# Latent attention's scores for the maxima: one call for four heads in place of two pairs

## The chip, the cores and the metric

The kernel runs on one core of a Trainium2 chip. The metric is the device time of one execution in microseconds (us); lower is better. The engines of the core work side by side, each on its own queue in program order, and wait for one another at semaphores: TensorE (PE, with its weight loads PEld), VectorE (DVE), ScalarE (ACT), GpSimd (POOL) and SyncE (SP), which only starts transfers here.

## What is computed

The network has two layers on a tensor of 8 batches x 256 tokens x 128 features: a log-sparse attention, a mixture of experts, an attention over Plücker lines, and last an attention through a latent vector with a second mixture of experts. Each part is followed by a normalisation. The change lies in the latent attention:

```python
q = (h @ Wq).reshape(B, S, HEADS, hd)
c = h @ Wdkv
k = (c @ Wuk).reshape(B, S, HEADS, hd)
v = (c @ Wuv).reshape(B, S, HEADS, hd)
scores = jnp.einsum('bqhd,bkhd->bhqk', q, k) / jnp.sqrt(jnp.asarray(hd, h.dtype))
scores = jnp.where(causal, scores, jnp.asarray(-1000000000.0, h.dtype))
a = jax.nn.softmax(scores, axis=-1)
out = jnp.einsum('bhqk,bkhd->bqhd', a, v).reshape(B, S, D)
```

with 16 heads of 8 features, 256 tokens and 8 batches.

## The kernel before, in words

**Two passes over the scores.** The softmax needs each query's maximum. For batch b the kernel first computes the scores with queries on the partitions (`query_scores`), and VectorE takes their maxima along the keys (`maxima`). The maxima are then turned and negated, and a second pass computes the scores with keys on the partitions (`key_scores`, att=1), adds the negative maxima by one more product (L1377), and ScalarE takes the exponentials (`probabilities`, L643). GpSimd sets what lies beyond the diagonal to zero (`causal`, L501), and `attend` (L1392) multiplies by the values and by ones.

**Heads in groups.** The 16 heads of a batch are worked in four steps r = 0 to 3 of four heads g = 0 to 3. The operands of head g lie in the tile `packs` on partitions 32g to 32g+31, so that a product of head g takes 32 rows of TensorE's array. Its scores go to PSUM bank 2+g. Both passes and both halves of them share these four banks.

**What one call of `query_scores(b, r)` issues.** The code works a pair of heads (0, 1), then a pair (2, 3). For each pair: a product of 128 keys for each head (first tile of queries), a product of 256 keys for each head (second tile), and then for each head a product of 128 rows that adds the causal mask, `future_bf`, onto the diagonal blocks (L1450). The last mask of a pair raises `ms_scores`. Ahead of a pair the code waits for its own banks: at r = 0 and 2 for the exponentials of that pair of an earlier `key_scores` (`exp_done`), and at r > 0 for VectorE's reading of the maxima of that pair at r-1 (`max_read`).

**Who reads.** `maxima(b, r)` on VectorE takes, for each pair, a reduction over 128 keys (L1061) and one over 256 keys (L1062), and raises `max_read`. After r = 3, `split_maxima` (L1068 to L1071) forms what TensorE turns in `turn_maxima` (L1459).

**Order.** The function `pipelined` issues the steps of each engine in a hand-written list, with an offset in batches for each. In one turn of the loop, which has scores for the maxima of batch j+2, probabilities of batch j+1 and the end of batch j, TensorE goes: `key_scores` 0, output product (L1402), `key_scores` 1, `pack` 0 (L1353, L1354), `attend` 0, `pack` 1, `key_scores` 2, transposes of the sum (L1170), **`query_scores` 0**, `attend` 1, **`query_scores` 1**, `pack` 2, `key_scores` 3, transposes of the rows (L1179), `attend` 2, router (L1466), **`query_scores` 2**, `pack` 3, `latent` (L1421, L1422), **`query_scores` 3**, `from_latent` (L1427, L1429), `attend` 3, `turn_maxima`. The first two batches have their scores in the part before the loop, where there is less other work. VectorE goes: division (L1047, L1050), residual sum (L777), maxima 0, moments of the layer norm (L788 to L799), maxima 1, normalised rows (L812), router logits (L1076), maxima 2, maxima 3, split maxima, low parts (L1040). ScalarE goes: exponentials 0 and 1, packs out 0 and 1 (L655), exponentials 2, packs out 2, exponentials 3, `hidden_out` (L686 to L688), packs out 3, `latent_out` (L669), `v_out_latent` (L673), `high_parts` (L650), `max_out` (L680, L681).

Of the kernel before, what the change touches and what calls it, by code (L numbers as in the profile page):

```python
# [16 lines left out]
P = 128  # L17
B, L, D = 8, 256, 128
TILES = L // P
# [148 lines left out]
def build(nc, d_x, d_wa, d_w1, d_w2, d_cols, d_rows, d_b2, d_wl, d_watt, d_wkv, d_w3, d_w4, d_const, const_at, d_out):  # L168
    with ExitStack() as ctx:
        places = {}  # L170

        def sb(name, shape, dt=F32):
            places[name] = -(-nc.sbuf_base // 32) * 32
            return ctx.enter_context(nc.sbuf_tensor(name, shape, dt))
# [72 lines left out]
        g = {n: sb("g_" + n, [P, NT, E]) for n in "c eq cand first second rest w over less".split()}  # L247
# [24 lines left out]
        packs = sb("packs", [P, 4, 2, L], F32R)  # L272
# [18 lines left out]
        ident_bf = sb("ident_bf", [P, P], BF16)  # L291
        future_bf = sb("future_bf", [P, P], BF16)
# [3 lines left out]
        bank = [psum[:, i, :] for i in range(8)]  # L296
# [5 lines left out]
        def sems(names):  # L302
            return [sem(n) for n in names.split()]
# [21 lines left out]
        s_ready, exp_done, masked, av_done, inv_ready, on_ready, hscale_ready, ht_ready, attention_loaded, attention_setup = sems(  # L325
            "s_ready exp_done masked av_done inv_ready on_ready hscale_ready ht_ready attention_loaded attention_setup")
# [772 lines left out]
        def _(pe):  # L1099
# [133 lines left out]
            for t in range(NT - 1):  # L1233
                last = pe.matmul(ps_rank[:, t + 1:, :], ones[:, :],
                                 tie[:, t:t + 1, :].to_broadcast([P, NT - 1 - t, E]),
                                 start=False, stop=(t == NT - 2))
# [196 lines left out]
            def query_scores(b, r):  # L1433


                n = B + b
                pe.wait_ge(*((rep_out_odd, 2 * n + (r + 1) // 2) if r % 2 else (rep_out_even, 2 * n + r // 2 + 1)))
                for pair in range(2):
                    if r in (0, 2):
                        pe.wait_ge(exp_done, 8 * (n - 1) + r + pair + 7)  # L1440
                    if r > 0:
                        pe.wait_ge(max_read, 8 * b + 2 * r + pair - 1)
                    both = (2 * pair, 2 * pair + 1)
                    for t, (c0, keys) in enumerate(((0, P), (P, L))):
                        for g in both:
                            q, k = (packs[32 * g:32 * g + 32, r, side, :] for side in range(2))
                            pe.matmul(bank[2 + g][:, c0:c0 + keys], q[:, t * P:(t + 1) * P], k[:, 0:keys],  # L1447
                                      start=(t == 0), stop=False, skip_group_check=True)
                    for g in both:
                        last = pe.matmul(bank[2 + g].rearrange("p (t x) -> p t x", t=TILES)[:, :, 0:P], ident_bf[:, :],  # L1450
                                         future_bf[:, None, :].to_broadcast([P, TILES, P]), start=False, stop=True,
                                         skip_group_check=True)
                    last.then_inc(ms_scores, 1)

            def turn_maxima(b):
                pe.wait_ge(split_max, b + 1)
# [20 lines left out]
            def pack_1(r):  # L1477
                return (lambda b: pack(b, r, 1), 2)

            pipelined(pe, [key_scores_1(0), (of_layer(attention_output, 1), 0), key_scores_1(1), pack_1(0), attend_1(0),  # L1480
                           pack_1(1), key_scores_1(2), (of_layer(turn_sum, 3), 0), (bind(query_scores, 0), 2), attend_1(1),
                           (bind(query_scores, 1), 2), pack_1(2), key_scores_1(3), (of_layer(turn_rows, 3), 0),
                           attend_1(2), (router_1, 0), (bind(query_scores, 2), 2), pack_1(3), (latent, 3),
                           (bind(query_scores, 3), 2), (from_latent, 3), attend_1(3), (turn_maxima, 2)])

# [60 lines left out]
```

## Time and profile before

| | |
|---|---|
| runs of the kernel | median 910.95 us of 3 (906.39 to 911.66) |
| the profiled execution's own time | 909.51 us |
| its span, first to last instruction | 907.8 us |
| mean granted TensorE clock, share of full speed | 0.892 |
| busy over the span | PE 717.9 us (79%), PEld 529.7, DVE 535.2 (59%), ACT 365.7 (40%), POOL 243.1 |
| latent attention's scores for the maxima, first to last | 560.1 to 756 us of the span |

Busy times are unions of the instructions' spans on an engine. The ends of matrix products are modelled, and products overlap in the array; so the starts tell more than the durations. Idle time in square brackets stands before a row, with what released it.

### The profile page before, as it was taken

The page shows a single profiled execution, that of the slowest core. Times are in us where ns is not written, and L with a number is a line of the kernel's source. Part 1 is how long each engine was busy: PE and PEld are TensorE (multiplying, and loading weights), DVE is VectorE, ACT ScalarE, POOL GpSimd, SP SyncE. Part 2 cuts the span into 40 slices and gives each one's busy share as a digit, 9 for nine tenths or more (in the row PEclk, how much of TensorE's full clock was granted, in tenths as well). Part 3 has the DMA queues.
Part 4 walks back from the last instruction along what each step waited for, and adds up shares of the span by engine and source line. Part 5 has one row for each costly group of instructions (what it writes and reads, how often), then busy time and mean ns, then how long its engine had stood idle before and what let it go on. Part 6 is the DMA issues. An engine that isn't in the chain of part 4 may idle for free.

```text
span 907.8 us, 15386 instructions
## 1 busy us (share of the span) xinstructions
PE 717.9 (79%) x5491; PEld 529.7 (58%) x5491; DVE 535.2 (59%) x1123; ACT 365.7 (40%) x584; POOL 243.1 (27%) x407
## 2 busy tenths in 40 slices
PE   3699998383899993776766666999998998399995
PEld 2688886362677762554444443565655555177774
DVE  0267765877478884555555523345544553478886
ACT  1111211152577660544344431334444444166663
POOL 6243531332000002344444335122333234000000
PEclk9689999697899997889899985679999999699998
DMA  8400000000000004000000000000000000000000
GB/s 287 178 1 0 0 1 0 1 0 0 1 1 0 1 1 185 1 1 2 0 0 0 0 1 1 1 2 1 2 0 0 0 1 2 0 1 7 12 6 24
DMA packets 6222, 16.40 MB, mean 18 GB/s; under 512 B 1360, under 2 KB 4256, under 8 KB 5024
## 3 DMA queue, kind: packets, MB, share of 16 engines
q1 hardware_dynamic: 4736, 7.98, 2.6%
q0 software_dynamic: 1440, 7.80, 2.4%
q8 instruction: 29, 0.48, 0.2%
q14 instruction: 17, 0.14, 0.0%
HBM read 14.80 MB, written 1.05 MB: 17 GB/s over the span
## 4 chain that ended last, share of the span: by engine, by line
issue 36%; PE 33%; DVE 21%; POOL 5%; ACT 4%; DVEq 1%; DMA 0%; POOLq 0%; ACTq 0%; SPq 0%
PE psum L1392 5%; PE psum L1120 4%; PE psum L1353 3%; PE psum L1447 2%; PE psum L1154 2%; ACT probs L643 2%; PE psum L1354 2%; PE psum L1450 2%; DVE head_max L1062 2%; DVE sum_inv L1047 2%; PE psum L1372 1%; DVE reach_part L903 1%; POOL hscale L444 1%; PE psum L1402 1%; POOL rstd L436 1%
## 5 line engine op out<-in xcount | busy, mean ns | idle before, releaser
L436 POOL TENSOR_TENSOR rstd<-var,half 128x2 f32<-128x2 f32 x40 | 27.8, 695 | 362.1 <-DVE var L802 325.0
L501 POOL TENSOR_SCALAR_AFFINE_SELECT probs<-probs 128x512 f32<-128x512 f32 x128 | 78.7, 639 | 157.6 <-ACT probs L643 157.6
L643 ACT ACTIVATE probs<-psum 128x768 f32<-128x768 f32 x128 | 97.4, 809 | 41.9 <-PE psum L1372 25.7
L957 DVE TENSOR_TENSOR h_gated<-h_act,psum 128x1024 f32<-128x1024 f32 x64 | 78.0, 1219 | 35.3 <-ACT h_act L607 20.4
L1392 PE MATMUL psum<-probs,v_masked 128*32 128x256 f32 (+1 forms) x1024 | 75.4, 357 | 12.0 <-POOL probs L501 11.8
L964 DVE TENSOR_TENSOR h_lo<-h_gated,h_hi 128x1024 fp32r<-128x1024 f32 x64 | 78.1, 1220 | 2.0 <-ACT h_hi L616 1.9
L616 ACT ACTIVATE h_hi<-h_gated 128x1024 fp32r<-128x1024 f32 x64 | 68.0, 1063 | 21.8 <-PE psum L1279 20.7
L655 ACT ACTIVATE packs<-psum 128x512 fp32r<-128x512 f32 x64 | 37.8, 598 | 91.1 <-PE psum L1354 90.9
L1392 PE MATMUL psum<-probs,ones_head 128*32 128x256 f32 (+1 forms) x1024 | 74.2, 349 | 0.0
L1061 DVE TENSOR_REDUCE head_max<-psum 128x2 f32<-128x256 f32 x64 | 27.0, 421 | 75.1 <-PE psum L1450 75.1
L426 POOL TENSOR_TENSOR prod<-qt,kt 128x256 f32<-128x256 f32 (+8 forms) x72 | 47.7, 697 | 33.7 <-PE psum L1120 26.7
L1277 PE MATMUL psum<-h_hi,down_hi 128*128 128x512 f32 x128 | 51.5, 402 | 5.1 <-DVE h_lo L964 5.1
L1353 PE MATMUL psum<-qk_hi,rep 128*128 128x256 f32 x128 | 46.8, 380 | 7.5 <-DVE qk_lo L1040 3.1
L1260 PE MATMUL psum<-x_hi,up_hi 128*128 128x512 f32 x128 | 51.7, 404 | 0.0
L1392 PEld LDWEIGHTS psum<-probs,v_masked 128*32 128x32 f32 x1024 | 30.6, 112 | 35.4 <-POOL probs L501 15.2
L1262 PE MATMUL psum<-x_hi,up_lo 128*128 128x512 f32 x128 | 51.2, 400 | 0.0
L1279 PE MATMUL psum<-h_hi,down_lo 128*128 128x512 f32 x128 | 50.2, 392 | 0.0
L1278 PE MATMUL psum<-h_lo,down_hi 128*128 128x512 f32 x128 | 50.2, 392 | 0.0
L1154 PE MATMUL psum<-yt,wa 128*128 128x256 f32 x160 | 45.9, 413 | 0.5 <-DVE yt L761 0.5
L1120 PEld LDWEIGHTS psum<-head_sum,prod 128*128 128x128 f32 x288 | 40.4, 221 | 9.3 <-POOL prod L426 8.7
L1120 PE MATMUL psum<-head_sum,prod 128*128 128x16 f32 x288 | 39.4, 281 | 8.0 <-POOL prod L426 8.0
L607 ACT ACTIVATE h_act<-psum,cols 128x512 f32<-128x512 f32 x64 | 40.5, 688 | 12.5 <-PE psum L1262 12.5
(255 smaller groups left out, 1599.5 us busy)
## 6 DMA issues: line engine op xcount, KB each, us to landing
rep<-d_const POOLq DMA_DIRECT2D x1, 2048.0 KB, 8.4
up_hi<-d_w POOLq DMA_DIRECT2D x2, 1024.0 KB, 7.6
down_hi<-d_w POOLq DMA_DIRECT2D x2, 1024.0 KB, 9.5
w_up<-d_w SPq DMA_DIRECT2D x1, 1280.0 KB, 9.8
w_down<-d_w SPq DMA_DIRECT2D x1, 1280.0 KB, 12.3
w_up<-d_w SPq DMA_DIRECT2D x1, 1024.0 KB, 4.8
w_down<-d_w SPq DMA_DIRECT2D x1, 1024.0 KB, 6.9
d_out<-xn SPq DMA_DIRECT2D x8, 128.0 KB, 1.8
```

The lines of the kernel that those rows point to most:

```text
L501: last = pool.affine_select(out=blocks, in_=blocks, compare_op=ALU.is_ge, fill=0.0, base=0, pattern=[[0, 4], [1, P]], channel_multiplier=-1)
L616: act.activation(h_hi[:, u % 2, :, :], h_gated[:, u % 2, :, :], ACT.Copy).then_inc(h_hi_ready, 1)
L643: act.activation(probs[:, r % 2, 2 * pair:2 * pair + 2, :], psum[:, 2 + 2 * pair:4 + 2 * pair, 0:3 * P], ACT.Exp, scale=(LINE_SCALE, SCALE ...
L957: dve.tensor_tensor(h_gated[:, u % 2, :, :], h_act[:, u % 2, :, :], bank[2 + u % 2][:, None, :].to_broadcast([P, HC, W]), ALU.mult).then_i ...
L964: dve.tensor_tensor(h_lo[:, u % 2, :, :], h_gated[:, u % 2, :, :], h_hi[:, u % 2, :, :].bitcast(F32), ALU.subtract).then_inc(h_lo_ready, 1)
L1120: last = pe.matmul(score[:, t, o, :], prod[:, o, t * P:(t + 1) * P], head_sum[:, :], start=True, stop=True)
L1154: last = pe.matmul(ps_o[:, 0:L], wa[:, 3, :], yt[:, o, :], start=(o == 0), stop=(o == NW - 1))
L1260: pe.matmul(out, w, hi, start=True, stop=False)
L1262: last = pe.matmul(out, w_rest, hi, start=False, stop=True)
L1277: pe.matmul(ps_o, w, h_hi[:, u % 2, c, :], start=(layer == 1 and u == 0 and c == 0), stop=False)
L1353: pe.matmul(out, rep[:, 2 * att + side, r, 0, :], qk_hi[:, side, :], start=True, stop=False)
L1392: last = pe.matmul(out[32 * g:32 * g + 32, t0:L], v, p, start=(r == 0 and t == 0), stop=(r == 3 and t == 1))
```

## The change

`query_scores` issues one group for all four heads in place of two groups for pairs: four products of 128 keys, four of 256 keys, then four masks. The two waits ahead of the first pair and the two ahead of the second become one each, for the later of the two values, and stand ahead of everything. `ms_scores` is still raised twice, after the second and after the fourth mask. The number of products, their operands and what VectorE reads are as before.

```diff
-                for pair in range(2):
-                    if r in (0, 2):
-                        pe.wait_ge(exp_done, 8 * (n - 1) + r + pair + 7)
-                    if r > 0:
-                        pe.wait_ge(max_read, 8 * b + 2 * r + pair - 1)
-                    both = (2 * pair, 2 * pair + 1)
-                    for t, (c0, keys) in enumerate(((0, P), (P, L))):
-                        for g in both:
...
-                    for g in both:
...
-                    last.then_inc(ms_scores, 1)
+                if r in (0, 2):
+                    pe.wait_ge(exp_done, 8 * (n - 1) + r + 8)
+                if r > 0:
+                    pe.wait_ge(max_read, 8 * b + 2 * r)
+                for t, (c0, keys) in enumerate(((0, P), (P, L))):
+                    for g in range(4):
...
+                for g in range(4):
...
+                    if g % 2:
+                        last.then_inc(ms_scores, 1)
```

In the loop, on TensorE, `query_scores` 0 stands between the transposes of the sum (L1170) and `attend` 1 (L1392). Before:

```order
L1170 MATMUL psum<-ident,zt 128x128
L1447 MATMUL psum<-packs 128x128 [waits exp_done,rep_out_even]
L1447 MATMUL psum<-packs 128x128
L1447 MATMUL psum<-packs 128x256 x2
L1450 MATMUL psum<-future_bf,ident_bf 128x2x128 x2
L1447 MATMUL psum<-packs 128x128 [waits exp_done]
L1447 MATMUL psum<-packs 128x128
L1447 MATMUL psum<-packs 128x256 x2
L1450 MATMUL psum<-future_bf,ident_bf 128x2x128 x2
L1392 MATMUL psum<-probs,v_masked 32x256 [waits masked]
```

And now, where the products' line is L1445 and the masks' is L1448:

```order
L1170 MATMUL psum<-ident,zt 128x128
L1445 MATMUL psum<-packs 128x128 [waits exp_done,rep_out_even]
L1445 MATMUL psum<-packs 128x128 x3
L1445 MATMUL psum<-packs 128x256 x4
L1448 MATMUL psum<-future_bf,ident_bf 128x2x128 x4
L1392 MATMUL psum<-probs,v_masked 32x256 [waits masked]
```

The second wait for `exp_done` has moved ahead of the first product, and the array goes from products to masks once, not twice.

Also on TensorE in the loop, the end of `query_scores` 1, `pack` 2 and the start of `key_scores` 3 (L1372), which waits for `max_read` itself. Before:

```order
L1447 MATMUL psum<-packs 128x128 [waits max_read]
L1447 MATMUL psum<-packs 128x128
L1447 MATMUL psum<-packs 128x256 x2
L1450 MATMUL psum<-future_bf,ident_bf 128x2x128 x2
L1353 MATMUL psum<-qk_hi,rep 128x256 [waits rep_out_even,lo_ready]
L1354 MATMUL psum<-qk_lo,rep 128x256
L1353 MATMUL psum<-qk_hi,rep 128x256
L1354 MATMUL psum<-qk_lo,rep 128x256
L1372 MATMUL psum<-packs 128x256 [waits max_read,exp_done,rep_out_odd]
```

And now, from the start of `query_scores` 1:

```order
L1445 MATMUL psum<-packs 128x128 [waits max_read,rep_out_odd]
L1445 MATMUL psum<-packs 128x128 x3
L1445 MATMUL psum<-packs 128x256 x4
L1448 MATMUL psum<-future_bf,ident_bf 128x2x128 x4
L1353 MATMUL psum<-qk_hi,rep 128x256 [waits rep_out_even,lo_ready]
L1354 MATMUL psum<-qk_lo,rep 128x256
L1353 MATMUL psum<-qk_hi,rep 128x256
L1354 MATMUL psum<-qk_lo,rep 128x256
L1372 MATMUL psum<-packs 128x256 [waits max_read,exp_done,rep_out_odd]
```

Here the wait for VectorE's second pair of maxima has moved ahead of the whole call; what follows it is in the same order as before.

## Rows read from the trace of the kernel before

**Rows 1.** Busy time by window: the window, its length, each engine (instructions), clock, DMA.

```profile
core 0: us, PE busy (x) PEld busy (x) DVE busy (x) ACT busy (x) POOL busy (x), PEclk, DMA share, GB/s
560.00:580.00 20.00, 18.07 (x93) 11.15 (x92) 9.25 (x20) 5.54 (x11) 0.89 (x2) 0.59 0.00 0
655.00:705.00 50.00, 45.27 (x506) 29.31 (x506) 24.16 (x61) 22.21 (x39) 14.93 (x26) 0.93 0.00 0
705.00:755.00 50.00, 45.09 (x526) 29.27 (x525) 26.32 (x65) 22.76 (x41) 14.93 (x26) 1.00 0.00 0
```

**Rows 2.** Timeline, TensorE, calls 0 and 1: start, length, what, count, [idle before].

```profile
640.31 0.50 PE L1447 MATMUL psum<-packs 32*128 32x128 f32 x4 [0.30 <-ACT probs L643]
640.74 0.39 PE L1450 MATMUL psum<-future_bf,ident_bf 128*128 128x256 bf16 x2
640.86 0.27 PE L1450 MATMUL psum<-future_bf,ident_bf 128*128 128x256 bf16 x1
641.06 0.49 PE L1447 MATMUL psum<-packs 32*128 32x128 f32 x4
641.81 0.66 PE L1392 MATMUL psum<-probs,v_masked 128*32 128x256 f32 x8
643.28 0.49 PE L1447 MATMUL psum<-packs 32*128 32x128 f32 x4
```

**Rows 3.** Timeline, TensorE: `key_scores` on four heads together, and on two.

```profile
634.98 0.47 PE L1372 MATMUL psum<-packs 32*128 32x256 f32 x8
646.21 0.45 PE L1372 MATMUL psum<-packs 32*128 32x256 f32 x4 [0.26 <-DVE head_max L1062]
```

**Rows 4.** Timeline, ScalarE and VectorE around calls 0 and 1.

```profile
639.44 1.51 ACT L643 ACTIVATE probs<-psum 128x768 f32<-128x768 f32 x2
641.16 0.42 DVE L1061 TENSOR_REDUCE head_max<-psum 128x2 f32<-128x256 f32 x1 [5.38 <-PE psum L1450]
643.03 0.49 DVE L788 BATCH_NORM_STATS2 stats<-psum 128x6 f32<-128x128 f32 x2
644.20 0.43 DVE L1061 TENSOR_REDUCE head_max<-psum 128x2 f32<-128x256 f32 x1
646.07 0.60 DVE L812 TENSOR_SCALAR hn<-psum,rstd 128x128 f32<-128x128 f32 x2
```

**Rows 5.** Timeline around calls 2 and 3 and the end of the turn.

```profile
649.41 0.49 PE L1447 MATMUL psum<-packs 32*128 32x128 f32 x4
650.27 0.43 DVE L1061 TENSOR_REDUCE head_max<-psum 128x2 f32<-128x256 f32 x1 [0.45 <-PE psum L1450]
651.54 0.68 DVE L1062 TENSOR_REDUCE head_max<-psum 128x2 f32<-128x512 f32 x1
652.38 0.49 PE L1447 MATMUL psum<-packs 32*128 32x128 f32 x4
655.53 0.19 DVE L1071 TENSOR_TENSOR max_split<-head_neg,max_split 128x32 fp32r<-128x32 f32 x1
656.08 0.69 DVE L1040 TENSOR_TENSOR qk_lo<-psum,qk_hi 128x512 fp32r<-128x512 f32 x1 [0.35 <-ACT qk_hi L650]
656.69 1.75 DVE L1047 RECIPROCAL sum_inv<-psum 128x256 f32<-128x256 f32 x1
```

**Rows 6.** Timeline of batch 7's call 3, behind the loop.

```profile
752.74 0.43 DVE L1061 TENSOR_REDUCE head_max<-psum 128x2 f32<-128x256 f32 x1 [0.57 <-PE psum L1450]
754.60 0.49 PE L1447 MATMUL psum<-packs 32*128 32x128 f32 x4 [0.69 <-ACT packs L655]
```

**Rows 7.** Timeline, TensorE, batch 0's first call, at the lower clock.

```profile
560.07 0.79 PE L1447 MATMUL psum<-packs 32*128 32x128 f32 x4
560.80 0.60 PE L1450 MATMUL psum<-future_bf,ident_bf 128*128 128x256 bf16 x2
560.99 0.42 PE L1450 MATMUL psum<-future_bf,ident_bf 128*128 128x256 bf16 x1
561.33 0.79 PE L1447 MATMUL psum<-packs 32*128 32x128 f32 x4
```

More of the change, by code:

```diff
@@ L1437, in query_scores @@
                 pe.wait_ge(*((rep_out_odd, 2 * n + (r + 1) // 2) if r % 2 else (rep_out_even, 2 * n + r // 2 + 1)))
-                for pair in range(2):
-                    if r in (0, 2):
-                        pe.wait_ge(exp_done, 8 * (n - 1) + r + pair + 7)
-                    if r > 0:
-                        pe.wait_ge(max_read, 8 * b + 2 * r + pair - 1)
-                    both = (2 * pair, 2 * pair + 1)
-                    for t, (c0, keys) in enumerate(((0, P), (P, L))):
-                        for g in both:
-                            q, k = (packs[32 * g:32 * g + 32, r, side, :] for side in range(2))
-                            pe.matmul(bank[2 + g][:, c0:c0 + keys], q[:, t * P:(t + 1) * P], k[:, 0:keys],
-                                      start=(t == 0), stop=False, skip_group_check=True)
-                    for g in both:
-                        last = pe.matmul(bank[2 + g].rearrange("p (t x) -> p t x", t=TILES)[:, :, 0:P], ident_bf[:, :],
-                                         future_bf[:, None, :].to_broadcast([P, TILES, P]), start=False, stop=True,
-                                         skip_group_check=True)
-                    last.then_inc(ms_scores, 1)
+                if r in (0, 2):
[4 more added lines that the diff above has]
+                    for g in range(4):
+                        q, k = (packs[32 * g:32 * g + 32, r, side, :] for side in range(2))
+                        pe.matmul(bank[2 + g][:, c0:c0 + keys], q[:, t * P:(t + 1) * P], k[:, 0:keys],
+                                  start=(t == 0), stop=False, skip_group_check=True)
+                for g in range(4):
+                    last = pe.matmul(bank[2 + g].rearrange("p (t x) -> p t x", t=TILES)[:, :, 0:P], ident_bf[:, :],
+                                     future_bf[:, None, :].to_broadcast([P, TILES, P]), start=False, stop=True,
+                                     skip_group_check=True)
+                    if g % 2:
+                        last.then_inc(ms_scores, 1)
             def turn_maxima(b):
```

## The prediction

> **What bounds the kernel now.** I read the busy times by window first. The scores for the maxima run from 560 to 756 us; there TensorE is busy some 90% of the time and VectorE some 50% [rows 1]. By these shares a shorter call on TensorE should help. But a share is an average, so I went through the timeline of one turn of the loop (631 to 657 us) and asked at each of the four calls what ends the wait before it and who uses its result.
>
> Four starts give the length of a call. Call 0 starts at 640.31 and its first mask at 640.74, so the products of a pair take 0.43. The second mask starts 0.12 after the first (640.86), and the next pair 0.20 after that (641.06). A pair is 0.75, and 641.81, where `attend` starts, closes a call of 1.50 us [rows 2].
>
> Who waits differs from call to call. At call 0 the releaser is ScalarE: the two exponentials of `key_scores` 2 start at 639.44 and take 1.51 together, and TensorE begins at 640.31, when the first is done [rows 2, 4]. From there VectorE is occupied without a hole: maxima 0 from 641.16, moments from 643.03, maxima 1 from 644.20, normalised rows at 646.07 [rows 4]. Two pairs of maxima take 643.03 - 641.16 = 1.87 us. `key_scores` 3 waits for them ("DVE head_max" before 646.21) [rows 3], and its exponentials and then `hidden_out` lead to the router and to call 2 at 649.41 [rows 5]. So in the front half of the turn TensorE isn't the bound; VectorE's chain from 641.16 on is. From call 2 to call 3 (649.41 to 652.38) TensorE runs on by itself [rows 5]. After call 3 the path goes over `from_latent`, ScalarE's `qk_hi` and VectorE's `qk_lo` (idle 0.35 for `qk_hi`, 656.08) to the division at 656.69, with which the next turn starts [rows 5].
>
> **A call afterwards.** That four heads can run side by side is in the trace: when both pairs of `key_scores` find their banks free, eight products take 0.47, against 0.45 for the four of one pair [rows 3]. So the products of four heads should take the 0.43 that those of two take, and the masks, each over all 128 rows of the array, still queue at 0.12. The call is 0.43 + 3 x 0.12 + 0.20 = 0.99: 0.51 less. At the lower clock the products take 0.73 (560.07 to 560.80), a mask 0.19, and the rest up to 561.33 is 0.34 [rows 7]: 1.64 in place of 2.52, 0.88 less. There are 32 calls (8 batches x 4), so if all of it reached the end the gain would be 32 x 0.51 = 16.3 us, and a little over 1 more for the calls at the lower clock.
>
> The first pair's scores are not ready earlier: the second mask, which raises the semaphore, starts 0.55 after the call's start in both kernels. VectorE sees nothing sooner, except for the second pair, for which it has no time yet, since a pair of maxima takes it 0.93.
>
> **Call 0 in the loop: later.** It now waits for both exponentials. The second ends at 639.44 + 1.51 = 640.95; with 0.06 for the signal (my estimate) the call starts at 641.01, not 640.31 [rows 2, 4]. Its first pair of scores comes 0.70 later, and so does VectorE's whole unbroken chain to 646.07, and behind it `key_scores` 3, the exponentials, `hidden_out` and call 2. TensorE itself is only 0.70 - 0.51 = 0.19 later at the end of call 0, but that helps nobody. Call 1 now waits for VectorE's second pair of call 0 (643.03 + 0.70 plus some 0.1 for the signal, against 643.28 before), and its data are still in time for VectorE, which is free at 644.90. The front costs **+0.70** a turn. The price could be 0.19, if VectorE had a hole to give; the rows show none.
>
> **Calls 2 and 3 in the loop: some back.** Call 2's end, `pack` 3 and `latent` come 0.51 earlier against its start. Call 3 would start that much earlier, but it now also waits for VectorE's second pair of call 2: the last reduction of it runs 651.54 to 652.22, so with the signal call 3 starts at about 652.29 rather than 652.38, only 0.09 sooner. Behind it `from_latent` gains 0.09 + 0.51 = 0.60, and so does `qk_hi`. But `qk_lo` is queued on VectorE behind maxima 3 and the split, which end at 655.53 + 0.19 = 655.72, less the 0.09. It starts at 655.66 instead of 656.08, and the division with it: **-0.42** a turn.
>
> A turn is 0.28 longer; for batches 2 to 6 that makes +1.4.
>
> **Batch 7**, behind the loop, pays the 0.70 too. Its call 3 waited for `packs` (idle 0.69, 754.60) [rows 6]; now VectorE's second pair, 752.74 + 1.95 = 754.69 plus the signal (1.95 as from 650.27 to 652.22), comes last: +0.17. No `from_latent` follows. Together **+0.9**.
>
> **Batches 0 and 1**, before the loop, have TensorE at the lower clock much of the time (0.59 in the first window [rows 1]) and no moments on VectorE between calls 0 and 1. In batch 0, call 1 must wait for VectorE and gives its gain back; call 2 saves up to 0.88 for all that follow; call 3's saving is hidden, since turning the maxima waits for VectorE. I take -0.7. In batch 1 the start is 0.70 later, less the 0.51; its tail gives 0.42 as above, and part of what the lower clock saves comes through. I take -0.6, with 0 and -2 as bounds. Together **-1.3**.
>
> **Sum:** +1.4 + 0.9 - 1.3 = +1.0 us. The profiled execution took 909.51, of which 907.8 is its span; the sum gives 910.5 there, and 911.95 against the median of 910.95. I predict **911.9 us**. Everything behind this stage (gates, experts) starts when it ends, and is unchanged.
>
> On the array, the row says that a pair's readers take 0.93 against 0.75 on TensorE, so faster products meet a slower reader. The Trainium skill (TensorEngine Tiling (Array Packing), "PSUM Bottleneck") has this as a rule that speaks against the change: after a speed-up by tiling, evacuating PSUM may become the bottleneck. Taken as absolute it would cancel the tail's gain as well, which is the second rival.
>
> **Rivals.**
> - *TensorE bounds after all: faster.* For it speaks the 90%. If the waits moved ahead had been satisfied anyway, all 32 calls would give 0.51: 910.95 - 16.3 = 894.6. Against it: the idle 0.30 before call 0 ends with the first exponential, so the second can't have been done. Chance 0.04.
> - *The tail gives nothing back.* If `qk_lo` or the division waited for something else that I put too early, six turns cost 0.70 each (+4.2), with batch 7's 0.17 and -1.3 before the loop: +3.1, 914.0. The row of 656.08 shows `qk_hi` as the last wait, against it. Chance 0.15. If only two heads ran side by side, each call's first scores would be some 0.2 to 0.3 later, with much the same result; it is in this chance.
> - *The clock falls more often: slower.* The change opens holes on TensorE before calls 0 and 1 in every turn. Some turns before have a stretch at 1.2 GHz: 655 to 705 was granted 0.93, 705 to 755 1.00 [rows 1]. 0.07 of 50 us is 3.5 us at half speed, two stretches, and each costs TensorE-bound work about half its length, 1.7 us. One such stretch in each of the six turns, on top of the forecast, would be 6 x 1.7 = 10.2: 922. From five of them on it is over 1% slower. The Trainium skill (TensorE: Matmul & The Clock Gate) ties the granted clock to how busy TensorE has been; by that rule the sign is right, but a hole of 0.70 in a turn of 25 us is little. Against it too: TensorE idled between and kept 1.00 from 705 to 755. Chance 0.04, and 0.06 for one to four of them (914 to 919).
>
> **How the numbers follow.** The forecast has 0.71, with its own range of +-3 us, which is less than the runs before spread (906.39 to 911.66). A measurement of this kernel can tell about 1% (9 us) from no change. Faster by over 1% is only the first rival and a part of what I can't name: 0.05. Slower by over 1% needs five stretches of the lower clock: 0.04. Within 1%: 0.91. For the range I take the forecast, the second rival and the smaller cases of the third, and the spread of the runs below: 905.5 to 917.
>
> **What would show it.** In the trace after: (1) a call takes 0.99 from its start to what follows, with eight products in one group and masks 0.12 apart; (2) before call 0 TensorE is idle some 0.70 longer, released by ScalarE's second exponential; (3) before call 1 there is a new idle stretch of some 0.35 (641.01 + 0.99 + 1.47 for `attend` is 643.47), released by VectorE's L1062; (4) the time from call 0 to call 2 stays at 9.1 us (640.31 to 649.41), since both start 0.70 later; (5) call 3 starts some 2.88 after call 2, not 2.97, released by L1062; (6) from call 3 to the division 3.98, not 4.31. The prediction is wrong if `maxima` 0 start as soon after the exponentials as before, or if the clock falls in turns where it had held.

## The result and the profile after

The changed kernel takes 920.91 us (median of 16 runs, 912.97 to 923.46), the kernel before 911.65 us (16 runs, 906.39 to 917.00). The ratio is 1.0102, with a 95% interval from 1.008 to 1.0124: some 9 us slower. Forecast were 911.9 us and a range from 905.5 to 917. A ratio counts only those runs of a kernel that lie within 1.5% of its fastest. The profiled execution took 923.12 us (span 921.4), against 909.51 (span 907.8).

The forecast for a call and for the order of waits shows up in the trace almost to the digit. This is the timeline of TensorE, ScalarE and VectorE in one turn of the changed kernel, around calls 0 and 1; products are line 1445 now and masks 1448. It answers to [rows 2, 4].

```profile
697.35 1.51 ACT L643 ACTIVATE probs<-psum 128x768 f32<-128x768 f32 x2
698.91 0.58 PE L1445 MATMUL psum<-packs 32*128 32x128 f32 x8 [1.00 <-ACT probs L643]
699.43 1.03 PE L1448 MATMUL psum<-future_bf,ident_bf 128*128 128x256 bf16 x4
700.07 0.42 DVE L1061 TENSOR_REDUCE head_max<-psum 128x2 f32<-128x256 f32 x1 [7.95 <-PE psum L1448]
700.39 1.10 PE L1392 MATMUL psum<-probs,v_masked 128*32 128x256 f32 x8
702.90 0.50 PE L1445 MATMUL psum<-packs 32*128 32x128 f32 x8
703.77 0.43 DVE L1061 TENSOR_REDUCE head_max<-psum 128x2 f32<-128x256 f32 x1 [0.60 <-PE psum L1448]
```

Call 0 starts 698.91 - 697.35 = 1.56 us after the exponentials, where it was 640.31 - 639.44 = 0.87: 0.69 later, forecast 0.70. The idle stretch before it is 1.00 in place of 0.30. But here the masks already take longer (four in 1.03, against 0.61 at the full clock), and `attend` 1 after them runs from 700.39 to 702.90, 2.51 us, against 641.81 to 643.28, 1.47. So call 1 starts 3.99 us after call 0, not the 2.97 of before. This is the lower clock. The end of the same turn answers to [rows 5]:

```profile
708.99 0.50 PE L1445 MATMUL psum<-packs 32*128 32x128 f32 x8
709.42 0.61 PE L1448 MATMUL psum<-future_bf,ident_bf 128*128 128x256 bf16 x4
711.86 0.50 PE L1445 MATMUL psum<-packs 32*128 32x128 f32 x8 [0.35 <-DVE head_max L1062]
715.01 0.19 DVE L1071 TENSOR_TENSOR max_split<-head_neg,max_split 128x32 fp32r<-128x32 f32 x1
715.12 0.68 DVE L1040 TENSOR_TENSOR qk_lo<-psum,qk_hi 128x512 fp32r<-128x512 f32 x1
715.72 1.75 DVE L1047 RECIPROCAL sum_inv<-psum 128x256 f32<-128x256 f32 x1
718.25 0.67 PE L1402 MATMUL psum<-ot,w_att 128*128 128x256 f32 x2 [0.85 <-DVE ot L1050]
```

Eight products and four masks go as forecast: masks start 0.43 after the call. Call 3 starts 2.87 after call 2 (forecast 2.88), released by VectorE's L1062, and the division 3.86 after call 3 (before 4.31, forecast 3.98). The next call 0 stands at 726.40:

```profile
726.40 0.74 PE L1445 MATMUL psum<-packs 32*128 32x128 f32 x8 [1.00 <-ACT probs L643]
```

The turn is 726.40 - 698.91 = 27.49 us. The free turns before were 24.8 (615.50 to 640.31), and the order of waits alone should have made them 25.1. The busy times by window, one for each kernel, tell where the rest went: the clock. First four stretches of the changed kernel, then the same four of the kernel before.

```profile
664.00:668.00 4.00, 3.84 (x48) 2.31 (x44) 0.42 (x1) 2.00 (x3) 2.69 (x5) 0.63 0.00 0
671.00:675.00 4.00, 3.65 (x40) 2.16 (x44) 2.54 (x8) 0.30 (x1) 0.00 (x0) 0.61 0.00 0
692.00:696.00 4.00, 3.84 (x40) 2.38 (x38) 0.13 (x1) 2.00 (x3) 2.38 (x4) 0.57 0.00 0
699.00:703.00 4.00, 4.00 (x48) 2.18 (x48) 2.76 (x9) 0.00 (x0) 0.00 (x0) 0.57 0.00 0
```

```profile
664.00:668.00 4.00, 3.45 (x45) 2.19 (x38) 0.38 (x2) 2.11 (x3) 0.33 (x1) 0.99 0.00 0
671.00:675.00 4.00, 3.74 (x52) 2.56 (x52) 2.11 (x6) 3.04 (x6) 2.37 (x5) 1.00 0.00 0
692.00:696.00 4.00, 3.44 (x54) 2.00 (x50) 1.84 (x4) 1.86 (x3) 0.00 (x0) 1.00 0.00 0
699.00:703.00 4.00, 3.64 (x50) 2.52 (x50) 0.83 (x4) 2.71 (x5) 2.13 (x4) 1.00 0.00 0
```

The clock is the third number from the end. In the changed kernel it is granted at 1.2 GHz twice in each of these turns: once behind the wait for the division (692 to 696), once at calls 0 and 1 (699 to 703). In the turns of batches 3 to 6 the second stretch begins 0.1 to 0.7 us after call 0 starts, which is just behind the idle 1.00; the first begins 1.4 to 1.9 us after the output product L1402 starts, before which TensorE idles 0.67 to 0.85. In 705 to 755 us the mean was 0.89 (before 1.00 [rows 1]), and 655 to 705 had 0.86 (before 0.93):

```profile
655.00:705.00 50.00, 42.98 (x464) 27.09 (x464) 24.46 (x60) 19.90 (x35) 12.89 (x23) 0.86 0.00 0
705.00:755.00 50.00, 43.24 (x480) 27.73 (x484) 22.36 (x54) 22.13 (x40) 13.18 (x24) 0.89 0.00 0
```

Less work was done in the same 50 us (480 products in place of 526), with more idle time between.

### The profile page after: what moved, and what is told of

Read it like the earlier page. It is cut to its first block, busy times and chain, and to the rows that moved or that the text cites. A ratio compares the mean times of both kernels' runs of the same rounds, so it can differ in the third digit from the quotient of the medians.

```text
span 921.4 us, 15362 instructions
## 1 busy us (share of the span) xinstructions
PE 717.1 (78%) x5491; PEld 529.5 (57%) x5491; DVE 535.0 (58%) x1123; ACT 365.9 (40%) x584; POOL 243.2 (26%) x407
## 4 chain that ended last, share of the span: by engine, by line
issue 35%; PE 32%; DVE 23%; POOL 5%; ACT 4%; DVEq 1%; DMA 0%; POOLq 0%; ACTq 0%; SPq 0%
PE psum L1392 6%; PE psum L1120 4%; DVE head_max L1062 3%; PE psum L1353 2%; PE psum L1154 2%; PE psum L1445 2%; DVE sum_inv L1047 2%; ACT probs L643 2%; PE psum L1448 2%; PE psum L1354 2%; DVE head_max L1061 1%; DVE reach_part L903 1%; PE psum L1372 1%; PE psum L1402 1%; POOL hscale L444 1%
## 5 line engine op out<-in xcount | busy, mean ns | idle before, releaser
L1392 PE MATMUL psum<-probs,v_masked 128*32 128x256 f32 (+1 forms) x1024 | 81.1, 382 | 12.4 <-POOL probs L501 12.3
L1392 PE MATMUL psum<-probs,ones_head 128*32 128x256 f32 (+1 forms) x1024 | 79.0, 372 | 0.0
L1392 PEld LDWEIGHTS psum<-probs,v_masked 128*32 128x32 f32 x1024 | 31.9, 118 | 39.6 <-POOL probs L501 15.1
L1392 PEld LDWEIGHTS psum<-probs,ones_head 128*32 128x32 f32 x1024 | 41.2, 125 | 13.2 <-issue 7.1
L1372 PE MATMUL psum<-packs 32*128 32x128 f32 (+1 forms) x512 | 42.1, 321 | 7.5 <-DVE head_max L1062 5.1
```

The costliest lines, as they stand in the source:

```text
L1372: last = pe.matmul(bank[2 + g][:, c0:c0 + L - t0], k[:, (c0 // L) * P:(c0 // L + 1) * P], q[:, t0:], start=(t0 == 0), stop=not att, skip_g ...
L1392: last = pe.matmul(out[32 * g:32 * g + 32, t0:L], v, p, start=(r == 0 and t == 0), stop=(r == 3 and t == 1))
```

## The experiments

All were timed in runs beside the kernel before on the same chip, except two second traces. The line numbers in an experiment's rows are its own. Two theories stood at the start. A: the hole before call 0 is the cause, by VectorE's later start and then by the clock. B: the call of four heads costs in itself.

**Calls 2 and 3 only**, calls 0 and 1 in pairs as before.

```diff
+                if r in (2, 3):
...
+                        for g in range(4):
...
+                    for g in range(4):
...
+                        if g % 2:
+                            last.then_inc(ms_scores, 1)
+                else:
+                    for pair in range(2):
...
```

> Calls 0 and 1 in pairs as before, calls 2 and 3 for four heads at once. Theory A (what costs is that call 0 starts one exponential later, which makes a hole on TensorE, and then that the clock is granted at 1.2 GHz in more stretches): neither stands here, so the front half of a turn is as before and the tail gives its 0.45 us back: 2 to 5 us faster than before, 907 to 910, with no second low stretch per turn around call 0. Theory B (the call of four heads itself costs, wherever it stands, or a shorter call leaves TensorE idle enough for the clock to fall): as slow as the changed kernel or nearly, 916 to 921.

Measured: ratio 1.001 (0.9985 to 1.0036), 911.97 us beside 910.92. B falls, since half of the calls are changed and nothing is lost. But A's gain (907 to 910) isn't there either. Its turns are very different in length. Two calls 0 in a row are 27.10 us apart, and two others 23.88, where the same turn took 24.52 before (718.20 to 742.72, also at 1.00):

```profile
637.07 0.49 PE L1464 MATMUL psum<-packs 32*128 32x128 f32 x4 [0.30 <-ACT probs L643]
664.17 0.49 PE L1464 MATMUL psum<-packs 32*128 32x128 f32 x4 [0.31 <-ACT probs L643]
...
717.08 0.49 PE L1464 MATMUL psum<-packs 32*128 32x128 f32 x4 [0.30 <-ACT probs L643]
740.96 0.49 PE L1464 MATMUL psum<-packs 32*128 32x128 f32 x4 [0.45 <-ACT probs L643]
```

```profile
655.00:705.00 50.00, 45.70 (x474) 29.37 (x475) 21.73 (x57) 20.53 (x36) 14.44 (x24) 0.86 0.00 0
```

The window from 655 to 705 had the clock at 0.86, where before had 0.93 [rows 1]. So far this says that the tail's gain is there in the short turns and eaten in the long ones; the kernels with filled holes below settle it.

**Calls 0 and 1 only**, the complement: `if r in (0, 1)` in the same diff.

> Calls 0 and 1 for four heads at once, calls 2 and 3 in pairs. Theory A: the whole loss stands here and none of the gain: at least as slow as the changed kernel, 920 to 925, with about two stretches of the lower clock in a turn. Theory B: about half of the loss, 915.

Measured: ratio 1.0145 (1.011 to 1.018), 924.66 us. The whole loss, and some more, stands in the front half, as A said.

**The waits only.** The pairs in their old order, with both waits of a call ahead of its first pair.

```diff
+                if r in (0, 2):
+                    pe.wait_ge(exp_done, 8 * (n - 1) + r + 8)
+                if r > 0:
+                    pe.wait_ge(max_read, 8 * b + 2 * r)
                 for pair in range(2):
-                    if r in (0, 2):
-                        pe.wait_ge(exp_done, 8 * (n - 1) + r + pair + 7)
-                    if r > 0:
-                        pe.wait_ge(max_read, 8 * b + 2 * r + pair - 1)
```

> The pairs and their order as before, but both waits of a call ahead of its first pair. Call 0 starts 0.70 us later and ends at its old length of 1.50. Theory A: the loss of the front half without any gain, calls 2 and 3 unchanged or slightly later: 920 to 926. Theory B (it is the grouping in fours): within 3 us of before plus 6 x 0.7 us, 912 to 916.

Measured: ratio 1.0248 (1.021 to 1.0286), 933.68 us, even above A's range. So the waits, and not the grouping, carry the loss; with the same waits, the shorter calls bring the time back from 2.5% above before to 1.0%. Both waits of every call were moved, but in the loop of its trace TensorE idles before call 0 alone (1.00, where it was 0.30) and before none of calls 1 to 3. Two of its windows:

```profile
655.00:705.00 50.00, 45.14 (x442) 28.25 (x440) 21.73 (x53) 18.28 (x33) 11.13 (x20) 0.80 0.00 0
705.00:755.00 50.00, 44.65 (x478) 29.00 (x478) 23.34 (x55) 22.66 (x40) 14.94 (x26) 0.93 0.00 0
```

The clock was at 0.80 in the first, lower than in that window of any other kernel here. A start 0.70 us later, once in a turn of 25 us, is enough for that.

**Calls 1 to 3**, with call 0 in pairs.

> Only call 0 in pairs, calls 1 to 3 for four heads at once. Theory A: call 0 starts with the first exponential again, so VectorE's maxima start as before and call 1's longer wait costs at most 0.1 us: as four23 within 2 us, 906 to 910. Theory B: 915 to 920. If a hole before call 1 matters too, it is between.

Measured: ratio 0.9973 (0.993 to 1.0017), which would be no difference. But its twelve runs went from 901.62 to 921.77, and the ratio counts only the five below 915; the median of all is 915.91, beside 910.92, which is 1.0055. Five runs point to A and the whole to B, so this kernel decides nothing between them. It shows that the same code can land 20 us apart: the pattern of the clock isn't fixed by the code in every kernel. The one execution that was traced is a long one (919.10), with a low stretch or two in each turn though call 0 started as early as before.

The next four separate the schedule from the clock: useless work on TensorE fills an idle place. The result of this work is overwritten at once. That it neither delays nor hastens the rest is seen in the turns at the full clock. Batch 6's takes 24.52 us in the kernel before (718.20 to 742.72) and 24.52 with the hole at the division filled (713.36 to 737.88); batch 3's takes 24.82 in the changed kernel with that hole filled and 24.84 with the one before call 0 filled too (641.39 to 666.23).

**The hole at the division filled, in the kernel before.** The hole is TensorE's wait for `ot` ahead of L1402.

```diff
-                pe.wait_ge(on_ready, att * B + b + 1)
-
                 pe.wait_ge(vrow_ready, att * B + upto(b + 3))
                 if att:
                     pe.wait_ge(lo_ready, B + upto(b + 3))
+                    for n in (L, P):
+                        pe.matmul(bank[0][:, 0:n], w_att[:, D:2 * D], w_att[:, 0:n], start=True, stop=True)
+                pe.wait_ge(on_ready, att * B + b + 1)
```

> The kernel before, with two useless products (256 and 128 rows, result overwritten) on TensorE ahead of its wait for the division, where it idles 0.7 to 1.0 us a turn. Theory A1 (the stretches at 1.2 GHz follow from the idle places in a turn, and cost about 1.7 us each): the three or four low stretches inside the loop become fewer: 2 to 5 us faster than before, 906 to 909. Theory A2 (where the clock falls doesn't hang on this hole): the same as before within 1 us, or up to 1 us slower.

Measured: ratio 0.9958 (0.9937 to 0.9979), 908.15 us. The kernel before becomes faster by doing more. Its window and two calls 0 in a row:

```profile
655.00:705.00 50.00, 47.08 (x544) 31.00 (x534) 26.59 (x66) 22.68 (x40) 14.99 (x26) 1.00 0.00 0
```

```profile
663.83 0.49 PE L1448 MATMUL psum<-packs 32*128 32x128 f32 x4 [0.30 <-ACT probs L643]
688.59 0.49 PE L1448 MATMUL psum<-packs 32*128 32x128 f32 x4 [0.30 <-ACT probs L643]
```

The clock holds (1.00 where it was 0.93), and a turn at the full clock is 24.76 us. What the low stretch behind the division had cost is seen in the kernel before, in the turn from batch 3's call 0:

```profile
640.31:666.76 26.45, 24.08 (x262) 15.47 (x262) 13.07 (x32) 11.33 (x21) 7.47 (x13) 0.94 0.00 1
```

That is 1.7 us more than 24.76.

**The hole before call 0 filled, in the changed kernel.**

```diff
+                for _ in range(5 if layer == 3 else 0):
+                    pe.transpose(ps_t[:, 0:P], z[:, 0:P], ident[:, :])
                 for t in range(TILES):
                     last = pe.transpose(ps_t[:, t * P:(t + 1) * P], z[:, t * P:(t + 1) * P], ident[:, :])
```

> The changed kernel with five useless transposes ahead of call 0 only. Theory A1: the low stretch around calls 0 and 1 vanishes, the one around the division stays: about half of the clock's cost back, 914 to 918. Theory A2: 920 to 922.

Measured: ratio 1.0208 (1.0164 to 1.0252), 932.76 us. Both expectations missed: it is slower by 12 us than the changed kernel without the filling. The idle stretch before call 0 is 0.43 now, not 1.00, and call 1 starts 2.9 us after call 0, so the clock no longer falls there:

```profile
703.02 0.50 PE L1447 MATMUL psum<-packs 32*128 32x128 f32 x8 [0.43 <-ACT probs L643]
705.90 0.50 PE L1447 MATMUL psum<-packs 32*128 32x128 f32 x8 [0.36 <-DVE head_max L1062]
```

But it falls at the division, here for twice as long as in the same turn of the changed kernel:

```profile
693.59 1.08 PE L1404 MATMUL psum<-ot,w_att 128*128 128x256 f32 x2 [0.85 <-DVE ot L1050]
```

```profile
693.70:700.50 6.80, 6.80 (x54) 4.33 (x54) 0.42 (x1) 2.25 (x4) 3.15 (x5) 0.50 0.00 0
```

6.8 us at half speed begin 0.1 us after that idle 0.85. And it falls between calls 1 and 2 in four of the turns of batches 2 to 6, where the changed kernel had that in one; here behind the waits of `key_scores` 3 for the maxima:

```profile
680.06:683.47 3.41, 3.41 (x36) 1.87 (x38) 0.20 (x1) 2.31 (x5) 1.77 (x3) 0.50 0.00 0
```

So filling the hole before call 0 in this way is no cure as long as the one at the division is open. Why it is worse than nothing filled, this trace doesn't show: its execution (927.73) is 5 us shorter than the median, and from the first call to the last it takes 202.1 us, where the changed kernel takes 202.5; what is longer there, 3.6 us, lies behind this stage.

**Both holes filled, in the changed kernel.**

> The changed kernel with both holes filled: five useless transposes ahead of call 0 (about 0.83 us in a hole of 1.0) and two useless products ahead of the wait for the division. Theory A1: both low stretches of a turn vanish, turns of about 25 us in place of 27.5: 909 to 914. Theory A2 (the loss is in the waits alone): 920 to 922.

Measured: ratio 1.0036 (1.0014 to 1.0059), 914.20 us, at the upper end of what A1 expected. The execution in the trace is the fastest of its twelve (910.18). Window of its profile:

```profile
655.00:705.00 50.00, 44.26 (x547) 30.43 (x545) 26.28 (x66) 22.69 (x40) 14.99 (x26) 1.00 0.00 0
```

**Only the hole at the division filled, in the changed kernel.**

> The changed kernel with the hole at the division filled and the longer hole before call 0 left open, the fourth corner of a square with the changed kernel (+9 us against before), the one with the hole before call 0 filled (+20) and the one with both filled (+2). If the hole at the division is what makes the clock fall: 912 to 916, about as with both filled. If both holes must be filled for it: 918 to 922. If the fillings cost time of their own: over 922.

Measured: ratio 0.9988 (0.9962 to 1.0013), 910.77 us, slightly below the expected 912 to 916. That is the fourth corner of the square. In the changed kernel: nothing filled 1.0102, only before call 0 1.0208, only at the division 0.9988, both 1.0036. So useless products at the division are enough, and the filling before call 0 made it worse each time, by the medians. The square has one flaw: the filling before call 0 is of transposes and the one at the division of ordinary products, so it doesn't separate the place from the kind of work. The fair comparison has the filling in both kernels: 0.9988 beside the 0.9958 of the kernel before with it. So of the 1.0% that the change cost, 0.3% are left, which these intervals can't tell from nothing. The timeline of TensorE in a turn of this kernel, at the full clock, with the filling of another turn as the last row:

```profile
642.48 0.50 PE L1446 MATMUL psum<-packs 32*128 32x128 f32 x8 [1.00 <-ACT probs L643]
645.34 0.50 PE L1446 MATMUL psum<-packs 32*128 32x128 f32 x8 [0.35 <-DVE head_max L1062]
651.58 0.50 PE L1446 MATMUL psum<-packs 32*128 32x128 f32 x8
654.45 0.50 PE L1446 MATMUL psum<-packs 32*128 32x128 f32 x8 [0.34 <-DVE head_max L1062]
667.30 0.50 PE L1446 MATMUL psum<-packs 32*128 32x128 f32 x8 [1.00 <-ACT probs L643]
...
684.75 0.92 PE L1401 MATMUL psum<-w_att 128*128 128x256 f32 x4
```

Here is the forecast's own arithmetic at last, without the clock: call 0 to call 1 2.86 (the idle 0.35 before call 1 stands as forecast), to call 2 9.10, call 2 to 3 2.87, and the whole turn 667.30 - 642.48 = 24.82. Against 24.76 that is +0.06 a turn; the next turn at the full clock, 24.88 (667.30 to 692.17), makes +0.12. The call itself takes 0.97 to `attend` (642.48 to 643.45).

The clock isn't always full in this kernel, though. Just behind the idle 1.00 to 1.16 before call 0 it still falls in three batches from 2 on (2, 5 and 7), as here in the turn from batch 5's call 0, whose low stretch is the second row:

```profile
692.17:717.96 25.79, 22.92 (x266) 15.10 (x267) 13.03 (x32) 11.34 (x20) 7.49 (x13) 0.93 0.00 0
692.43:695.84 3.41, 3.41 (x40) 1.77 (x39) 2.39 (x7) 0.00 (x0) 0.00 (x0) 0.50 0.00 0
```

A stretch at call 0 costs 25.79 - 24.88 = 0.9 us, against the 1.7 of one at the division.

**The filling with calls 1 to 3 changed, and with calls 2 and 3 changed.**

> Call 0 in pairs, calls 1 to 3 for four heads, and the hole at the division filled. Theory A1: free turns of 24.0 to 24.4 us without low stretches: 901 to 906, faster than both kernels. Theory A2: as without the filling, 912 to 917.

> Calls 0 and 1 in pairs, calls 2 and 3 for four heads, hole at the division filled. Without filling it was +1 us against before, with turns of 24 us where the clock held and 25.5 to 28.4 where it did not. If the clock is what ate the gain of the tail, the turns are 24.1 to 24.3 and the time 902 to 906, like calls 1 to 3 with the filling. If not, 908 to 912.

Measured: 0.9906 (0.9882 to 0.993), 902.86 us, as expected, and 0.9847 (0.981 to 0.9885), 897.88 us, 4 us below what was expected. The second is 1.5% faster than the kernel before, and 23 us faster than the changed one. Its window and two calls 0 in a row:

```profile
655.00:705.00 50.00, 46.52 (x548) 31.15 (x545) 26.80 (x66) 24.20 (x42) 14.98 (x26) 1.00 0.00 0
```

```profile
661.98 0.50 PE L1465 MATMUL psum<-packs 32*128 32x128 f32 x4 [0.30 <-ACT probs L643]
686.16 0.49 PE L1465 MATMUL psum<-packs 32*128 32x128 f32 x4 [0.31 <-ACT probs L643]
```

A turn at the full clock is 24.18, 0.58 less than 24.76. This is what calls 2 and 3 in fours give when neither VectorE's chain starts later nor the clock falls. The same kernel without the filling had no gain at all: 1.001 against 0.9847.

**Second traces** of the changed kernel and of the one before.

> The changed kernel itself, for a second trace. If two low stretches a turn belong to the change and not to one execution, they stand here too: turns of 27 to 28 us, 918 to 924.

> The kernel before itself, for a second trace. Turns of 24.8 us without and about 26.5 with a low stretch, at most one low stretch a turn in the loop: 906 to 914.

Measured: 920.84 and 913.71 us. Two calls 0 of the changed kernel are 27.55 apart again, of the kernel before 26.52 (a turn with one low stretch, as 26.54 in its first trace):

```profile
668.91 0.50 PE L1445 MATMUL psum<-packs 32*128 32x128 f32 x8 [1.00 <-ACT probs L643]
696.46 0.55 PE L1445 MATMUL psum<-packs 32*128 32x128 f32 x8 [1.00 <-ACT probs L643]
```

```profile
670.90 0.49 PE L1447 MATMUL psum<-packs 32*128 32x128 f32 x4 [0.30 <-ACT probs L643]
697.42 0.49 PE L1447 MATMUL psum<-packs 32*128 32x128 f32 x4 [0.30 <-ACT probs L643]
```

So in these two kernels the pattern belongs to the code and not to one execution (calls 1 to 3 in fours, with its 20 us of spread, is different). The start of the stage doesn't: the first call of batch 0 came at 560.1 and 564.1 us in the two traces of before, at 564.1 and 562.1 in those of after, with the same code ahead of it. Of the 13.6 us between the first two profiled executions some 4 are this scatter; from the first call of batch 0 to the last call of batch 7 the kernel before took 194.5 us (560.07 to 754.60) and the changed one 202.5 (564.07 to 766.59), 8 us more. The last 1.6 us lie behind this stage.

## Why the prediction was wrong

**What a call costs** was right: 0.97 for 0.99, with products side by side and masks queued (0.43 to the first mask in the rows above). So were the later start of call 0 (0.69 for 0.70; the signal, estimated at 0.06, took 698.91 - 698.86 = 0.05), the idle 0.35 before call 1, and call 3 held by VectorE (2.87 for 2.88).

**The tail's gain** was too small. I had -0.42 a turn (by my own terms, 655.72 less 0.09, it should have been -0.45). The division comes 0.45 earlier against call 3 (3.86 for 4.31), not the 0.33 I took, because `qk_lo` starts 0.11 after L1071's start (715.01, 715.12) and doesn't wait for its printed end. With the 0.10 before call 3 that is 0.55, and the measured turn says a little more came through: the schedule costs about +0.1 a turn (+0.06 and +0.12) where I had +0.28. Over five turns that is about 1 us, in the change's favour.

**Batches 0 and 1** gave more than -1.3 too: batch 1's first call to batch 2's took 24.51 us (590.12 to 614.63), against 28.51 (586.99 to 615.50), since more of it ran at the full clock (mean 0.93 for 0.76). But batch 2's turn then took 29.21 (614.63 to 643.84) for 24.81 (mean 0.82 for 1.00). The two nearly cancel, and in both the clock differs. **Batch 7** took 13.12 from call 0 to call 3 (753.47 to 766.59) for 11.88: 1.2 more, where 0.17 was forecast, with a low stretch behind call 0.

**The step that failed** is the third rival, "the clock falls more often". I named it and gave it only 0.04 and 0.06 as chances, by "a hole of 0.70 in a turn of 25 us is little" and "TensorE idled between and kept 1.00". Neither held. The clock fell twice in each turn of the loop, where before it had fallen once in two of them, and this is the loss, as far as the runs can tell: at the full clock the two kernels differ by about 0.1 us a turn, and with the division's hole filled in both, by 0.3%.

The rival had the place only half right. It looked at the holes before calls 0 and 1, which the change opens, and not at the one at the division, which stood there before, and where the filling that won the time back stands. In batches 2 to 6 of the kernel before that hole was 0.58 to 0.92 long, and the clock fell behind the two longest (0.92 and 0.87); in the changed kernel it fell at all five, of 0.67 to 0.93. Its price of 1.7 us fits a stretch at the division (26.45 - 24.76); one at call 0 costs 0.9, and together they make the 27.49 - 24.82 = 2.67 of a turn with both. (The recorded "3.5 us at half speed" for 0.07 of 50 us is a slip: 3.5 us is what was lost, by 7 us at half speed in two stretches, which is 1.7 lost in each, as used.) That its 922 for one more stretch a turn is so near the 920.91 is partly luck: the turns of batches 5 and 6 got two stretches more, those of 3 and 4 one, and batch 1 won 4.0 us.

The Trainium skill (TensorE: Matmul & The Clock Gate, Part 1) had the sign, that activity of TensorE releases its clock; I set its rule aside on the strength of one window of 50 us. That window's 1.00 was no margin: some 0.7 us more of idle time in a turn was enough to lose it, and four useless instructions a turn (0.92 us by their modelled ends) kept the clock full in the turns of batches 2 to 6 of the kernel before.

**That the reader would be the bottleneck** held in the front, where no part of the 0.51 saved reached VectorE: call 2 came 9.10 after call 0 in both. It didn't cancel the tail's gain, which is the 24.18 for 24.76 with calls 2 and 3 in fours.

**What stays open.** The runs don't say why the filling before call 0 makes it slower, with or without the other (932.76 for 920.91, 914.20 for 910.77); neither trace holds the difference (the stage took 202.1 us for 202.5, and 189.2 for 190.8). Transposes before call 0 were never set against products there, so place and kind of the filling stay mixed. Nor do the runs say why the clock falls behind 0.67 of idle time in one schedule and not behind 0.82 in another. Call 0 wasn't tried alone in fours, nor was a filling of other idle places.

## What to carry to other kernels

When TensorE is the engine whose clock may fall, an edit that frees its time is not done with a count of microseconds: ask where in the loop it will now idle, and whether the granted clock over that loop has been at 1.00 with anything to spare. If it is at 0.93 to 0.97 in some windows, try useless products in the largest wait first; here they were worth 0.4% by themselves, 1.1% on top of the changed kernel, and 1.6% on top of the half of the change that was good. A filling can also cost: useless transposes before call 0 made the changed kernel 1.1% slower. And before joining two groups of work that wait for different things, compare the time between the two signals (0.70) with what joining saves (0.51), and do it only where the signals have long come.

## What the runs showed of the hardware

- Eight products of 32 rows, in four row groups, start within one call and reach the masks 0.43 us later, the same as four in two row groups: the array took four heads in the time of two.
- More work on TensorE can shorten a program: two extra products a turn (four instructions, 0.92 us by their modelled ends) in a hole of 0.58 to 0.92 took the granted clock of 655 to 705 us from 0.93 to 1.00 and the time from 912.57 to 908.15 us.
- The clock's pattern can repeat from run to run of the same code (27.5 us turns in both traces of the changed kernel) or not (twelve runs of one kernel from 901.62 to 921.77 us), and an idle place that is harmless in one schedule has a fall behind it in another that differs by 0.7 us.
